# A block of linear attention and a butterfly feed-forward: a new order of the steps in the queues of four engines

### What is the reference?

```python
sa, ca, ga, sb, cb, gb = split(silu(c) @ wmod)           # one vector of 128 each, per batch
h = layernorm(x) * (1 + ca) + sa
q, k = elu(h @ Wq.T + bq) + 1, elu(h @ Wk.T + bk) + 1    # 16 heads of 8
v = h @ Wv.T + bv
kv = einsum('nshd,nshm->nhmd', k, v)                     # linear attention: sums over all rows
z = 1 / einsum('nlhd,nhd->nlh', q, k.sum(1) + 1e-6)
ctx = einsum('nlhd,nhmd,nlh->nlhm', q, kv, z)
x = x + ga * (layernorm(ctx @ Wd.T + bd + h) * gamma + beta)
h = layernorm(x) * (1 + cb) + sb
h = gelu(butterfly(h @ W_exp + b_exp, up_weights) + up_bias)       # 512 wide, 9 stages
x = x + gb * (butterfly(h, down_weights) @ W_con + b_con + down_bias)
```

### What does the change do?

The functions of the steps are the same; only the order of the calls in the queues of GpSimd, ScalarE, VectorE and TensorE is new, with the two lists of PSUM turns that follow from it. The diff, cut to the lists and to the first part of the VectorE and GpSimd queues and the middle of TensorE's; the rest is reordered in the same manner, ScalarE's queue too:

```diff
-TRANSPOSES = ("n0 n1 w n2 n3 r n4 d q0 q1 n5 n6 n7 q2 b q3 q4 f0 f1 q5 f2 q6 f3 q7 f4 f5 f6 f7").split()
+TRANSPOSES = ("n0 n1 w n2 r n3 n4 n5 q0 q1 d n6 n7 q2 b q3 f0 f1 q4 q5 f2 f3 q6 q7 f4 f5 f6 f7").split()
-PRODUCTS = ("i0 i1 i2 i3 wd k0 m0 a0 q0 a1 k1 m1 a2 wu k2 m2 a3 a4 k3 m3 a5 a6 a7").split()
+PRODUCTS = ("i0 wd i1 i2 i3 k0 m0 a0 a1 q0 k1 m1 a2 k2 wu a3 m2 k3 a4 a5 m3 a6 a7").split()
...
             scale1(4)
             scale_r(0)
-            attention_diagonal()
+            scale_r(1)
             divisor(0)
             divisor(1)
-            scale_r(1)
             add_beta(0)
+            scale_r(2)
             add_beta(1)
             add_beta(2)
             add_beta(3)
-            scale_r(2)
+            scale2(0)
             scale_r(3)
-            scale2(0)
+            scale2(1)
             divisor(2)
-            divisor(3)
             mix1(0, q1)
             gated(0)
...
             product_top(1, r_dn)
             phi(2)
             divisors(0)
+            divisors(1)
             divide(0)
-            divisors(1)
+            divide(1)
             phi(3)
-            divide(1)
             attention_out(0)
-            mix1a()
-            product_top(0, r_up)
             stats2(0)
             attention_out(1)
+            product_top(0, r_up)
+            stats2(1)
+            phi(4)
+            save_kv(1)
+            mix1a()
             mix1b()
-            save_kv(1)
-            phi(4)
-            stats2(1)
             divisors(2)
+            phi(5)
+            divide(2)
+            residual(0)
+            phi(6)
             divisors(3)
-            divide(2)
-            phi(5)
-            residual(0)
             attention_out(2)
             divide(3)
+            save_kv(2)
+            phi(7)
+            residual(1)
+            attention_out(3)
...
+            kv_products(2)
+            q_transposes(3)
             w_up_product()
-            kv_products(2)
-            qk_product(7, 1)
-            q_transposes(3)
-            sums(6)
-            m_product(2)
+            sums(7)
+            transposes3(0)
             attention(3)
-            q_transposes(4)
-            transposes3(0)
-            attention(4)
             up(0, 0)
             up(0, 1)
+            up(0, 2)
+            m_product(2)
             transposes3(1)
-            sums(7)
-            up(0, 2)
-            kv_products(3)
-            down(0, 0)
+            q_transposes(4)
             up(0, 3)
             up(1, 0)
             up(1, 1)
+            up(1, 2)
+            up(1, 3)
+            kv_products(3)
+            down(0, 0)
```

More of the change, by code:

```diff
@@ L544, in _ @@
             scale1(0)
+            scale1(1)
+            scale1(2)
             input_scale(1)
@@ L547, in _ @@
             input_scale(3)
-            scale1(1)
-            scale1(2)
+            columns()
             scale1(3)
-            columns()
+            attention_diagonal()
             scale1(4)
             scale_r(0)
-            attention_diagonal()
+            scale_r(1)
             divisor(0)
             divisor(1)
-            scale_r(1)
             add_beta(0)
+            scale_r(2)
             add_beta(1)
@@ L561, in _ @@
             add_beta(3)
-            scale_r(2)
+            scale2(0)
             scale_r(3)
-            scale2(0)
+            scale2(1)
             divisor(2)
-            divisor(3)
             mix1(0, q1)
             gated(0)
-            scale2(1)
+            scale_r(4)
+            divisor(3)
             mix1(1, q2)
             mixed1()
-            mix0(0, q1)
             scale3(0)
             gated(1)
-            scale_r(4)
             divisor(4)
+            divisor(5)
+            scale3(1)
+            mix0(0, q1)
+            mix0(1, q2)
+            mixed0()
+            gate_w_down(0)
             scale2(2)
-            scale3(1)
-            mix0(1, q2)
+            scale2(3)
             gated(2)
[L581 to L584, removed]
-            scale2(4)
[L586 to L591, removed]
+            divisor(6)
+            gated(3)
+            scale3(2)
+            scale_r(5)
+            gate_w_down(1)
+            scale3(3)
+            divisor(7)
+            scale2(4)
+            scale2(5)
             add_beta(4)
-            scale3(3)
+            gated(4)
+            gated(5)
             scale_r(6)
-            gate_w_down(2)
-            gated(4)
-            scale2(5)
             add_beta(5)
-            gated(5)
-            scale_r(7)
             scale3(4)
             scale3(5)
+            scale_r(7)
+            add_beta(6)
+            add_beta(7)
             scale2(6)
+            gate_w_down(2)
             scale2(7)
             gated(6)
-            add_beta(6)
-            add_beta(7)
             gated(7)
             scale3(6)
+            scale3(7)
             gate_w_down(3)
-            scale3(7)
         @block.scalar
@@ L744, in _ @@
             tanh_c()
+            save_wT()
+            norm1(0, 2)
+            norm1(1, 2)
             save_biases()
-            norm1(0, 2)
-            save_wT()
-            norm1(1, 2)
             save_n1T(0)
@@ L751, in _ @@
             norm1(2, 0)
+            save_first()
             clamp(0, 0)
+            save_wdT()
             clamp(0, 1)
+            save_n1T(2)
             exps(0)
-            save_first()
             norm1(3, 0)
             clamp(1, 0)
-            save_n1T(2)
-            save_n1T(3)
             clamp(1, 1)
             exps(1)
+            save_rows()
             norm1(4, 0)
-            save_rows()
             norm1(5, 0)
-            save_wdT()
+            save_n1T(3)
             save_g(0)
@@ L769, in _ @@
             exps(2)
+            norm1(6, 0)
             save_n1T(4)
+            save_n1T(5)
             clamp(3, 0)
             clamp(3, 1)
+            save_m(0)
             exps(3)
-            save_m(0)
-            save_rT()
             save_qT(0)
-            norm1(6, 0)
+            norm1(7, 0)
+            save_qT(1)
             clamp(4, 0)
             clamp(4, 1)
-            save_qT(1)
-            save_q0()
+            save_rT()
             exps(4)
             save_g(1)
-            norm1(7, 0)
-            save_n1T(5)
-            save_n1T(6)
+            save_q0()
             norm2(0)
@@ L789, in _ @@
             clamp(5, 1)
-            save_m(1)
+            save_n1T(6)
             exps(5)
-            save_n1T(7)
-            save_qT(2)
-            norm2(1)
             clamp(6, 0)
             clamp(6, 1)
+            save_n1T(7)
+            save_m(1)
             exps(6)
+            save_qT(2)
             save_g(2)
-            save_w_up()
-            norm3(0)
+            norm2(1)
             clamp(7, 0)
+            save_up_bias()
             clamp(7, 1)
             exps(7)
-            save_up_bias()
-            save_m(2)
             gelu_table()
+            norm3(0)
             save_qT(3)
-            norm2(2)
-            save_qT(4)
+            save_w_up()
             save_h3T(0)
             norm3(1)
-            save_g(3)
             gelu(0, 0)
             gelu(0, 1)
+            save_h3T(1)
             gelu(0, 2)
-            save_h3T(1)
+            gelu(0, 3)
+            save_g(3)
+            save_m(2)
+            gelu(1, 0)
+            gelu(1, 1)
+            save_qT(4)
+            norm2(2)
             norm2(3)
-            gelu(0, 3)
-            gelu(1, 0)
+            gelu(1, 2)
+            save_qT(5)
             norm3(2)
-            save_qT(5)
-            gelu(1, 1)
-            save_m(3)
[L824 to L835, removed]
+            gelu(1, 3)
+            save_h3T(2)
+            norm3(3)
+            gelu(2, 0)
+            gelu(2, 1)
+            save_h3T(3)
+            gelu(2, 2)
+            norm2(4)
+            norm2(5)
+            save_m(3)
             gelu(2, 3)
@@ L838, in _ @@
             gelu(3, 1)
+            save_qT(6)
+            norm3(4)
             gelu(3, 2)
-            norm3(4)
+            save_qT(7)
+            gelu(3, 3)
+            save_h3T(4)
             norm3(5)
[L842 to L845, removed]
+            save_h3T(5)
             gelu(4, 0)
-            save_h3T(5)
             gelu(4, 1)
             gelu(4, 2)
+            norm2(6)
             gelu(4, 3)
             gelu(5, 0)
-            norm3(6)
-            norm3(7)
+            norm2(7)
             gelu(5, 1)
@@ L856, in _ @@
             gelu(5, 3)
+            norm3(6)
             save_h3T(6)
-            save_h3T(7)
+            norm3(7)
             gelu(6, 0)
@@ L861, in _ @@
             gelu(6, 2)
+            save_h3T(7)
             gelu(6, 3)
@@ L1087, in _ @@
             modulation2()
+            gates()
+            stats1(4)
             save_wp(1)
-            stats1(4)
-            gates()
             phi(0)
             save_wp(2)
+            product_low(0)
             save_ca()
-            product_low(0)
```

(190 more changed lines are left out.)

### What does the profiler show before the change?

The page is one execution under the profiler, slowest core; times in us unless marked ns, Lnnn a source line. Parts: engine busy times, 40 slices in busy tenths (PEclk is TensorE's granted clock), DMA queues, the critical chain, the costliest instruction groups (busy, mean ns, idle before and its releaser), DMA issues.

```text
span 143.2 us, 2493 instructions
## 1 busy us (share of the span) xinstructions
PE 127.2 (89%) x744; PEld 98.5 (69%) x744; DVE 99.8 (70%) x343; ACT 97.1 (68%) x194; POOL 99.3 (69%) x143
## 2 busy tenths in 40 slices
PE   0498999999996949675999999999999999999991
PEld 0366897876895839565765955985995775855690
DVE  3687996899999999996799599939931990010011
ACT  1334997987897939788749598487789287635500
POOL 7696548669986999998999999978769392000000
PEclk9999999999999999996899999999999999999999
DMA  4994002052000000000000010010020101020011
GB/s 149 280 324 102 13 12 81 5 148 75 0 0 5 0 2 0 0 0 0 0 5 0 0 73 5 2 73 2 0 76 2 73 0 73 0 78 0 0 73 73
DMA packets 7324, 6.46 MB, mean 45 GB/s; under 512 B 2654, under 2 KB 4876, under 8 KB 7312
## 3 DMA queue, kind: packets, MB, share of 16 engines
q1 hardware_dynamic: 6728, 5.98, 13.5%
q10 hardware_dynamic: 584, 0.33, 0.7%
HBM read 4.21 MB, written 2.11 MB: 44 GB/s over the span
## 4 chain that ended last, share of the span: by engine, by line
PE 64%; DVE 20%; issue 5%; ACT 4%; POOL 4%; POOLq 0%; DVEq 0%; ACTq 0%
PE bank L1325 18%; PE bank L1307 16%; PE bank L1187 5%; PE bank L1287 5%; PE bank L1252 3%; DVE qk L897 3%; PE bank L1231 2%; DVE qn L924 2%; PE bank L1199 2%; PE bank L1295 2%; PE bank L1279 2%; PE bank L1176 2%; DVE x L953 2%; DVE bn L940 2%; DVE f L1059 2%
## 5 line engine op out<-in xcount | busy, mean ns | idle before, releaser
L1325 PEld LDWEIGHTS bank<-w_down_g,act 128*128 128x128 f32 x256 | 30.4, 192 | 5.2 <-issue 4.5
L1325 PE MATMUL bank<-w_down_g,act 128*128 128x128 f32 x256 | 32.3, 278 | 0.0
L1307 PE MATMUL bank<-h3T,w_up 128*128 128x512 f32 x64 | 29.8, 593 | 0.0
L694 ACT ACTIVATE act<-bank,b_up 128x512 f32<-128x512 f32 x32 | 21.3, 685 | 10.1 <-PE bank L1307 10.1
L968 DVE TENSOR_TENSOR x<-bank,x 128x512 f32<-128x512 f32 x8 | 5.5, 689 | 27.8 <-PE bank L1325 27.8
L1307 PEld LDWEIGHTS bank<-h3T,w_up 128*128 128x128 f32 x64 | 11.1, 191 | 8.6 <-issue 8.0
L675 ACT ACTIVATE n<-x,nb,rs 128x128 f32<-128x128 f32 x32 | 13.2, 485 | 3.0 <-POOL nb L464 2.9
L663 ACT ACTIVATE nh<-hs,nb,rs 128x128 f32<-128x128 f32 x32 | 13.0, 486 | 0.8 <-POOL nb L456 0.8
L413 POOL TENSOR_TENSOR n<-n,rep 128x512 f32<-128x512 f32 x8 | 11.1, 1385 | 1.6 <-PE bank L1199 1.6
L1187 PE MATMUL bank<-wp,hT 128*128 128x256 f32 x48 | 12.2, 384 | 0.0
L1287 PE MATMUL bank<-m_mat,qT 128*128 128x128 f32 x64 | 9.7, 299 | 2.3 <-ACT qT L657 2.3
(11 more groups left out here) (153 smaller groups left out, 263.8 us busy)
## 6 DMA issues: line engine op xcount, KB each, us to landing
x<-L_attn_input_tensor_dram SPq DMA_DIRECT2D x8, 256.0 KB, 6.0
out_dram<-x SPq DMA_DIRECT2D x8, 256.0 KB, 2.0
rep<-rows_dram SPq DMA_DIRECT2D x4, 192.0 KB, 3.4
wmod_s<-in_L_wmod_dram SPq DMA_DIRECT2D x1, 256.0 KB, 3.8
q<-in_L_ffn_W_exp_dram SPq DMA_DIRECT2D x1, 256.0 KB, 2.8
wcon_s<-in_L_ffn_W_con_dram SPq DMA_DIRECT2D x1, 256.0 KB, 2.6
wmod_s<-in_L_wmod_dram ACTq DMA_DIRECT2D x1, 128.0 KB, 3.5
q<-in_L_attn_Wq_dram ACTq DMA_DIRECT2D x1, 64.0 KB, 2.8
```

Of the source, the lines that this page charges most:

```text
L694: sc_e.activation(act[:, g % 2, c, :], bank[2 + u % 3][:, :], ACT.Gelu, bias=b_up[:, c:c + 1]).then_inc(gelu_done, 1)
L1307: pe.matmul(bank[2 + u % 3][:, :], w_up[:, c, :], h3T[:, g % 2, :], start=True, stop=True).then_inc(up_mm, 1)
L1325: ins = pe.matmul(to[:, t * P:(t + 1) * P], act[:, g % 2, c, t * P:(t + 1) * P], w_down_g[:, g // 2, c, :], start=False, stop=(c == CH - 1 ...
```

### How long did it take before?

| | |
|---|---|
| time, median of 3 runs (lowest to highest) | 147.65 us (147.33 to 147.83) |
| the profiled execution's own time | 145.15 us |
| its span | 143.2 us |
| TensorE matmul busy | 127.2 us, 89% |
| VectorE busy | 99.8 us, 70% |
| GpSimd busy | 99.3 us, 69% |
| ScalarE busy | 97.1 us, 68% |
| mean granted clock of TensorE | 0.988 |

### Did it help?

The kernel now needs 1.4% more time.

| | before | changed |
|---|---|---|
| median of 20 runs (lowest to highest) | 147.06 us (143.87 to 147.83) | 147.46 us (146.88 to 148.20) |
| ratio, 95% interval | | 1.0141 (1.0121 to 1.0162) |
| the profiled execution's own time | 145.15 us | 147.54 us |
| its span | 143.2 us | 145.8 us |
| VectorE busy | 99.8 us | 106.9 us |

The kernel before runs at two levels, 143.9 to 146.0 us in eight of the 20 runs and 146.8 to 147.8 us in the other twelve; the ratio compares with the lower one, at which its profile was also taken, while the medians of all runs differ by 0.4 us only.

What follows compares the result with a forecast made beforehand. The prediction took VectorE to bound the stretch between 42 and 66 us, with TensorE busy nearly all the time from about 78 us. Sum: 147.65 - 2.5 (VectorE's stretch) - 0.5 (slow clock) = 144.6 us, range 142.2 to 147.6.

Steps and rivals of the forecast that it cites:

- What bounds the kernel: Between 42 and 66 us: VectorE busy 23.5 of 24 us sets the pace, TensorE stands still 3.1 and 3.6 us.
- The mechanism: Beside GpSimd products, VectorE steps on SBUF operands stretch (0.69 to 1.74 us); maxima reading PSUM keep their length.
- about 2.5 us net saved in VectorE's stretch: VectorE's stretched steps between 31 and 66 us, 3.0 us plus 1 us estimated, come off partly; passed on to TensorE.
- a division (1.05 us too long): Product of two SBUF operands on VectorE: 1.74 us beside GpSimd's beta additions, 0.69 us alone.
- a variance step (0.82): Tiny VectorE step taking 0.99 us beside a GpSimd product; counted as 0.82 us of stretch.
- a residual addition (1.09): VectorE addition taking 1.78 us beside a GpSimd product; counted as 1.09 us of stretch.
- 1 us for smaller ones: Smaller stretched VectorE steps of the same kind between 31 and 66 us, estimated at 1 us more.
- The maxima come earlier, so the up products can start earlier.: All maxima come earlier, so up products can start before the last attention steps, which then fill TensorE; no separate size.
- The slow clock: Granted clock 0.87 instead of 1.00 in the stretch behind; fewer stalls should save half a microsecond.
- The work of TensorE behind it is unchanged: Behind VectorE's stretch TensorE's work stays the same, its last 19.3 us full; no saving counted there.
- The way to the other side: Fourth group's maxima behind two stretched divisions: waiting products start about 2.3 us later, about 149 us; slower by over 0.3%: 0.19.

### Why the prediction failed

**The main cause.** The new order puts eight small VectorE steps, which mix the up weights from SBUF to SBUF (`mix1a`, `mix1b`), behind the save of the second key sums, just when GpSimd starts a row of seven large products. They take 8.6 us there, 3.4 in the kernel before; with GpSimd held back until they were done, and nothing else changed, they take 2.05 us, and the kernel 143.06 us instead of 147.46, 1.9% under the kernel before. With the eight steps five calls earlier in VectorE's queue and no wait added they take 3.0 us, and the kernel 144.10 us. The maximum `phi(5)`, that of the sixth group, stands behind them; TensorE stands still for 6.75 us waiting for it, and then works for about 6 us at the lower clock level. The place of the steps counts too: behind the next maximum, `phi(6)`, they take 3.0 us, but other work then waits for them, and the kernel took 148.71 us.

**What bounds the kernel.** The prediction said that VectorE sets the pace between 42 and 66 us, that TensorE stands still there and that the clock falls behind it. This was right, and the loss arose in that stretch.

**The mechanism.** That steps with their operands in SBUF are stretched beside a GpSimd product, and the maxima that read PSUM are not, was right: in the changed kernel the 16 maxima take 0.67 to 0.69 us each, whatever stands beside them, and the four steps of line 1066 take 1.13 to 1.42 us, the length of a GpSimd product, instead of 0.34. The Trainium skill, SBUF — State Buffer, section "SBUF: two separate sides", says that VectorE and GpSimd share one pair of SBUF ports, which is locked for a whole instruction. The one step for each product in this trace agrees.

**The step that failed** is the term "about 2.5 us net saved in VectorE's stretch". It was added up from steps that the change was to take out of the neighbourhood of GpSimd's products: a division (1.05 us too long), a variance step (0.82) and a residual addition (1.09), with 1 us for smaller ones. What would stand beside those products in their place was not asked. Two rows of the changed kernel:

```profile
34.81 1.72 DVE L924 TENSOR_TENSOR qn<-qk,z 128x512 f32<-128x512 f32 x1
...
67.75 1.74 DVE L953 TENSOR_TENSOR x<-nh,x 128x512 f32<-128x512 f32 x1
```

The first division still takes 1.72 us (1.74 before), the second 0.99 (0.69 before), and the residual addition 1.74 (1.78 before), now beside two divisor products. Only the variance step came off, with 0.17 us instead of 0.99: together about 0.6 of the 3.0 us. And the eight mixing steps grew from 3.4 to 8.6 us, four earlier ones of the same kind from 1.3 to 3.2, so VectorE's busy time rose by 7.1 us instead of falling. That the large additions of beta now stand beside VectorE work that reads PSUM is true; the queue was not read on to the next place where GpSimd has a row of products.

**The size of the forecast.** Without the loss the new order does about what was forecast, 0.981 of the time before with GpSimd held back, where 144.6 of 147.65 us is 0.979; but not by the forecast's sum. In that run too a division takes 1.70 us and a residual addition 1.76, and VectorE is busy for 101.3 us over the whole run, 1.5 more than before. TensorE had worked for 56.4 us when its first `up` product started there, against 54.0 us by the same time in the kernel before; which part of the order gave this was not separated. That the measured 147.46 us still lies in the stated range of 142.2 to 147.6 is luck: the sum started from 147.65 us, while its rows come from an execution of 145.15 us.

**The maxima come earlier, so the up products can start earlier.** Right only with the stretch taken away: the first `up` product starts at 70.5 us before, 71.5 in the changed kernel and 66.6 with GpSimd held back.

**The slow clock.** Half a microsecond was to be saved by fewer stalls; it became worse, a mean of 0.965 instead of 0.988. What the low level alone costs here is not shown. From the product that waited for `phi(5)` to the first `up` product the changed kernel needs 15.7 us, with GpSimd held back and the clock at 1.00 it needs 15.2; but there VectorE is busy for 13.6 of them instead of 12.3, while TensorE's same products take 12.3 us instead of 14.5. The late maximum is what the two runs differ by: that product starts 4.5 us later in the changed kernel, the first `up` 4.9 us and the last addition 4.4 us later.

**"The work of TensorE behind it is unchanged".** In sum it is, but more of it now stands behind the first `up` product. From there to the last addition the order before needs 69.5 us, the new one 71.2 to 71.9 in each of its five traces. In the changed kernel TensorE is busy for 70.56 us of it instead of 69.35: the attention products of the fifth group with their transposes and one call of `m_product` moved behind the first `up`, one call of `sums` in front of it. That is 1.2 of the 1.7 us; the rest, 0.5 us in the changed kernel and 1.0 with GpSimd held back, is standstill. So an earlier first `up` is worth less than it looks: with GpSimd held back it comes 3.9 us earlier than before, the last addition 1.7 us.

**The way to the other side** was seen in kind and misplaced: the prediction feared that the maximum of the fourth group, behind two stretched divisions, would come 2.3 us later and hold up TensorE. That one came 1.1 us later (38.13 instead of 37.04 us); the expensive one is two groups on.

### What carries over to other kernels?

When a queue is reordered, list for every place with large GpSimd products which VectorE steps now stand there with their operands in SBUF, small ones above all: here a step of 0.28 or 0.34 us took over 1.1 us in seven of eight cases. What counts is whose wait such a row of steps lies in; a semaphore that holds GpSimd back for 2 us gained 4.4 us, and putting the row five calls earlier in VectorE's queue gained 3.4 us. Moving the victims later did not help here, since TensorE's queue is fixed too: 148.71 us, and 147.88 with the product that reads them first moved as well.

### What was not expected of the hardware?

The seven GpSimd products beside the eight steps took 1.05 to 1.35 us, and the first four of them 1.35, 1.05, 1.27 and 1.26 us, where with GpSimd held back they took 1.27, 1.05, 1.27 and 1.27; so GpSimd hardly paid for the meeting; VectorE paid nearly all of it, 6.6 us. And in each run in which TensorE stood still for over 6 us at a stretch (6.75, 6.6 and 6.2 us) the granted clock was 0.50 before TensorE went on, while with GpSimd held back, where no wait behind the start was longer than 1.7 us, the mean granted clock of the profiled execution was 1.00. It does not take one wait of 6 us: with the steps and the up bias later the longest was 2.8 us, with others shortly before it, and the clock was 0.79 and 0.78 in the two stretches of 12 us from 54 us on. The Trainium skill, TensorE: Matmul & The Clock Gate, section "Part 1: The HAM clock gate", names the two levels, 1.2 GHz when idle and 2.4 GHz when busy. The granted clocks of 0.50 and 1.00 in these traces agree.
